# Fused adaptive FFN pair: another order of the first tiles, agg weights placed by GpSimd, and the last tile's last product in two halves

**Trace summary.** The page is one execution under the profiler, slowest core; times in us unless marked ns, Lnnn a source line. Parts: engine busy times, 40 slices in busy tenths (PEclk is TensorE's granted clock), DMA queues, the critical chain, the costliest instruction groups (busy, mean ns, idle before and its releaser), DMA issues.

```text
span 129.9 us, 4301 instructions
## 1 busy us (share of the span) xinstructions
PE 115.2 (89%) x1754; PEld 76.5 (59%) x1754; DVE 77.4 (60%) x186; ACT 43.5 (33%) x85; POOL 68.7 (53%) x97
## 2 busy tenths in 40 slices
PE   4907999998499799998999999999999997999960
PEld 1401654763257477765757776877777685578740
DVE  6222068882983299129938873993887399546431
ACT  0400506247702741554144316304331630331100
POOL 6960004751983357703880884487088448755510
PEclk9975556999955999999999999999999999999999
DMA  1899999995999910925675932505132240222222
GB/s 48 216 214 305 209 244 200 200 208 156 227 213 231 227 27 8 282 49 172 156 230 135 272 105 78 161 5 163 47 122 82 84 161 0 81 81 81 81 86 81
DMA packets 11234, 18.60 MB, mean 143 GB/s; under 512 B 1608, under 2 KB 2504, under 8 KB 11216
## 3 DMA queue, kind: packets, MB, share of 16 engines
q1 hardware_dynamic: 10416, 17.66, 51.5%
q10 hardware_dynamic: 512, 0.62, 2.3%
q0 software_dynamic: 288, 0.06, 0.3%
HBM read 14.12 MB, written 4.19 MB: 141 GB/s over the span
## 4 chain that ended last, share of the span: by engine, by line
PE 74%; DVE 6%; DMA 6%; issue 5%; ACT 4%; SPq 2%; DVEq 0%; ACTq 0%
PE ps L355 23%; PE ps L400 11%; PE ps L403 10%; PE ps L392 10%; PE ps L385 8%; DMA cond_w_raw<-in_L_cond_c_weight_dram 6%; PE ps L377 3%; DVE res L631 2%; ACT xq L737 2%; ACT ysb L731 2%; PE ps L329 2%; PE ps L343 2%; PE ps L280 1%; PE ps L304 1%; SPq L195 1%
## 5 line engine op out<-in xcount | busy, mean ns | idle before, releaser
L355 PE MATMUL ps<-xs,conv_st 32*32 32x256 f32 x1280 | 32.4, 445 | 1.7 <-ACT ysb L731 1.7
L835 POOL TENSOR_TENSOR x<-xr,delta 128x512 f32<-128x512 f32 x16 | 18.6, 1165 | 27.8 <-DVE delta L616 27.8
L841 POOL TENSOR_TENSOR z_lo<-z,z_hi 128x512 fp32r<-128x512 f32 x16 | 20.4, 1275 | 5.7 <-ACT z_hi L743 4.6
L355 PEld LDWEIGHTS ps<-xs,conv_st 32*32 32x32 f32 x1280 | 17.3, 110 | 10.2 <-issue 5.2
L586 DVE TENSOR_REDUCE row_max<-ysb 128x2 f32<-128x512 f32 x16 | 10.8, 679 | 18.6 <-ACT ysb L731 18.6
L743 ACT ACTIVATE z_hi<-z 128x512 fp32r<-128x512 f32 x16 | 10.1, 631 | 34.7 <-DVE z L624 34.7
L400 PE MATMUL ps<-sign,z_hi 128*128 128x512 f32 x64 | 18.7, 414 | 1.8 <-DVE res L631 1.7
L392 PEld LDWEIGHTS ps<-mix,x 128*128 128x128 f32 x128 | 17.5, 200 | 2.5 <-issue 0.4
L385 PE MATMUL ps<-wq,xq 128*128 128x512 f16 x64 | 16.6, 381 | 1.5 <-ACT xq L737 1.2
L392 PE MATMUL ps<-mix,x 128*128 128x128 f32 x128 | 17.9, 285 | 0.0
L403 PE MATMUL ps<-sign,z_lo 128*128 128x512 f32 x64 | 17.3, 392 | 0.0
(11 more groups left out here) (104 smaller groups left out, 93.3 us busy)
## 6 DMA issues: line engine op xcount, KB each, us to landing
xs<-in_x_dram SPq DMA_DIRECT2D x30, 256.0 KB, 5.2
xr<-in_x_dram SPq DMA_DIRECT2D x16, 256.0 KB, 3.8
out_dram<-res SPq DMA_DIRECT2D x16, 256.0 KB, 2.0
q_raw<-in_L_ffn_weight_dram SPq DMA_DIRECT2D x4, 256.0 KB, 6.0
xs<-in_x_dram ACTq DMA_DIRECT2D x2, 256.0 KB, 7.0
sign_raw<-in_L_ffn_kernel_dram SPq DMA_DIRECT2D x1, 256.0 KB, 8.0
w_sb<-in_L_cond_W_dram ACTq DMA_DIRECT2D x1, 64.0 KB, 3.7
w_sb<-in_L_cond_W_dram SPq DMA_DIRECT2D x1, 64.0 KB, 6.6
```

The source lines that it names most:

```text
L355: mm = pe.matmul(Y[r][C * j:C * (j + 1), HL * qs[0]:HL * (qs[-1] + 1)], conv_st[C * r:C * (r + 1), m].rearrange("k o p -> k (o p)"), xs[C ...
L835: nc.gpsimd.tensor_tensor(x1[:, t % NX1, :], xr[:, t % 4, :], delta[:, t % 2, :], ALU.add)\
L841: nc.gpsimd.tensor_tensor(z_lo[:, t % NH, :], z[:, t % 2, :], z_hi[:, t % NH, :].bitcast(F32), ALU.subtract)\
```

**Old kernel.**

| what | value |
|---|---|
| device time, median of 3 runs | 133.8 us (132.2 to 134.32) |
| the profiled execution's own time | 131.44 us |
| its span, first to last instruction | 129.9 us |
| PE busy | 115.2 us, 89% of the span |
| DVE / POOL / ACT busy | 77.4 / 68.7 / 43.5 us |
| mean granted PE clock | 0.921 of full speed |
| PE's part of the chain that ended last | 74% |

**Task.**

```python
# layer 0: grouped convolution with a condition, then an int8-quantised product
y  = conv1d(x, conv_w, padding=4, groups=4) + (cond @ cond_w.T)[:, :, None] + fside[None, :, None]
a  = max|y| over columns / 127;  yq = round(y / a)          # per sample and channel
w  = max|W|  over columns / 127;  wq = round(W / w)
x1 = x + ((yq @ wq.T) * a * w).astype(float16)
# layer 1: a mixture of eight 32x32 matrices per sample, then a product with signs
h   = gelu(gelu(cond @ W0 + b0) @ W1 + b1);  att = softmax(h @ W2 + b2)
z   = einsum("boi,bih->boh", einsum("bk,koi->boi", att, mix_w), x1) + (att @ mix_b)[:, :, None]
out = x1 + scale * (z @ (2 * kernel - 1))
```

**Change tried.** The diff touches four places.

- **The first loads.** `cond_w_raw` and `w1_sb` are issued on ACT's queue, ahead of ACT's two loads of `x`, not on SP's behind its loads of `x`. SP's four loads of the weight matrix (`load_q`) wait for tile 0's `x`, not for `w1`. The convolution's weights are turned by five transposes of all 128 rows in place of ten, and copied out of PSUM by four smaller reductions in place of two. Warm-up matmuls are 11, 3, 2 in place of 11, 2, 4.
- **From the first phase to the loop.** ACT no longer writes blocks of `mix`; it copies all 64 rows that POOL needs to `agg_sb`, ahead of `quantised(0)`, and POOL places eight blocks in place of four. POOL makes `sign` in two halves, each behind a `first_sum`. The second pair's convolution stands in the loop as one piece of five steps. `mix_tile(0)` stands behind it, and the four `spread_bias` go into other banks: one ahead of that convolution, three in round `t` = 4. The wait for the last of them stands ahead of `ffn1_tile(0)`. `QTURN` exchanges two banks.
- **The last pair's scales.** `scales(14, 2)` stands on DVE right behind `maxima(15)` in round 14, ahead of `dequantise(12)`; before it stood in round 15.
- **The last tile's end.** `ffn1_last(15)` writes its product in two halves of 256 columns into banks TURN and ACC, so it doesn't wait for `result(14)` to read FIN; two `result_half` and two `store_half` follow.

```diff
-    WARM = (11, 2, 4, 0)
+    WARM = (11, 3, 2)
...
-        QTURN = [ACC, TURN, ACC, TURN]
+        QTURN = [TURN, ACC, TURN, ACC]
+        SPREAD = [Z, FIN, FIN, FIN]
+        LAST = [TURN, ACC]
...
+            def store_half(t, h):
+                half = slice(HL * h, HL * (h + 1))
+                sp.wait_ge(res_ready, t + 1 + h)
+                sp.dma_start(out_rows[P * t:P * (t + 1), half], res[:, t % 4, half]).then_inc(stored[t % 4], 16)
...
-            sp.dma_start(w1_sb[:], w1).then_inc(w1_in, 16)
-            sp.dma_start(cond_w_raw[:], cond_w).then_inc(cond_w_in, 16)
+            sp.wait_ge(x_in[0][0][0], 32)
             load_q(0)
             load_q(1)
-            sp.wait_ge(w1_in, 16)
             load_q(2)
+            sp.wait_ge(x_in[0][0][1], 32)
             load_q(3)
-            sp.wait_ge(x_in[0][0][1], 32)
             load_x(2, 0)
+            sp.wait_ge(q_in[0], 16)
             load_x(2, 1)
...
-            def spread_bias(n, last_turn):
+            def spread_bias(n):
 
                 pe.wait_ge(aggb_rows, 32)
                 pe.wait_ge(consts_set, 3)
-                if n == 0:
-                    pe.wait_ge(agg_copied, 3)
-                else:
-                    pe.wait_ge(xq_ready, last_turn + 1)
-                pe.matmul(FIN if n == 0 else TURN, ones_r[:], aggb_row[:, 512 * n:512 * (n + 1)], start=True, stop=True).then_inc(bc_mm, 1)
+                need(pe, bc_copied, n)
+                pe.matmul(SPREAD[n], ones_r[:], aggb_row[:, 512 * n:512 * (n + 1)], start=True, stop=True).then_inc(bc_mm, 1)
...
+            def ffn1_last(t):
+
+                pe.wait_ge(hi_ready, t + 1)
+                pe.wait_ge(xq_ready, t + 1)
+                pe.wait_ge(delta_ready, t + 1)
+                for h in range(2):
+                    for c in range(LC):
+                        pe.matmul(LAST[h][:, 0:HL], z_hi[:, t % NH, P * c:P * (c + 1)],
+                                  sign[:, c, HL * h:HL * (h + 1)], start=(c == 0), stop=False)
+                pe.wait_ge(lo_ready, t + 1)
+                for h in range(2):
+                    for c in range(LC):
+                        mm = pe.matmul(LAST[h][:, 0:HL], z_lo[:, t % NH, P * c:P * (c + 1)],
+                                       sign[:, c, HL * h:HL * (h + 1)], start=False, stop=(c == LC - 1))
+                    mm.then_inc(ffn1_done, 1)
...
-            pe.wait_ge(agg_copied, 3)
-            pe.wait_ge(agg_spread, NB)
-            conv_inputs(1, [0])
-            for m in range(MS - 2):
-                conv_step(1, [0], m)
-            spread_bias(0, 1)
-            mix_tile(0)
-            conv_step(1, [0], MS - 2)
-            conv_step(1, [0], MS - 1).then_inc(conv_done, 1)
+            spread_bias(0)
+            pe.wait_ge(agg_copied, 2)
+            pe.wait_ge(agg_spread, 2 * NB)
             for t in range(4, NT + 5):
-                if t % 2 == 0 and 4 < t < NT:
+                if t % 2 == 0 and t < NT:
                     conv(t // 4, [t // 2 % 2])
+                if t == 4:
+                    spread_bias(1)
+                    mix_tile(0)
                 if 2 <= t - 2 < NT:
                     turn_tile(t - 2)
+                if t == 4:
+                    spread_bias(2)
                 if t == 5:
-                    pe.wait_ge(bc_copied, 1)
-                    pe.wait_ge(sign_ready, 1)
+                    pe.wait_ge(bc_copied, 4)
+                    pe.wait_ge(sign_ready, 2)
...
-                if t in (5, 6, 7):
-                    spread_bias(t - 4, t - 2)
...
+                if t == 4:
+                    spread_bias(3)
...
-                if t % 2 == 1 and t < NT:
+                if t % 2 == 1 and t < NT - 1:
                     scales(t - 1, 2)
...
                 if t % 2 == 0 and t < NT:
                     maxima(t + 1)
+                if t == NT - 2:
+                    scales(t, 2)
                 if 2 <= t - 2 < NT:
                     dequantise(t - 2)
+            result_half(NT - 1, 0)
+            result_half(NT - 1, 1)
...
+            act.dma_start(cond_w_raw[:], cond_w).then_inc(cond_w_in, 16)
+            act.dma_start(w1_sb[:], w1).then_inc(w1_in, 16)
...
-                for b in range(NB):
-                    last = act.activation(mix_block(b, 1), agg_block(b, 1), ACT.Copy)
-                last.then_inc(agg_copied, 1)
...
+            for ol in range(2):
+                for b in range(NB):
+                    need(pool, agg_spread, NB * ol + b)
+                    nc.gpsimd.tensor_copy(mix_block(b, ol), agg_block(b, ol, agg_sb)).then_inc(agg_spread, 1)
```

74 lines of the change are left out of this document (42 added, 32 removed).

**Outcome.** The kernel now needs 3.7% less time.

The changed kernel takes 127.75 us (median of 5 runs, 126.05 to 128.04), the kernel before beside it 133.8 (5 runs, 131.5 to 137.13): a ratio of 0.9632, 95% interval 0.9521 to 0.9743. The forecast was 128.0, range 126.6 to 132.6. In a later comparison the same two kernels took 128.92 and 131.34 us, a ratio of 0.978, interval 0.9706 to 0.9855, so that a gain of 2% is not certain from it; why the gain was smaller there is a subject of the experiments. The ratios leave out disturbed runs, the medians don't.

What follows compares the result with a forecast made beforehand. The steady loop was taken as bound by PE at full clock, with gains only ahead of and behind it. Terms -1.5 - 1.1 - 1.3 - 1.5 + 0.8 - 1.2 = -5.8 us, from 133.8 to 128.0; range 126.6 to 132.6.

Steps and rivals of the forecast that it cites:

- half speed after 35 us: Sign that the forecast is wrong: PE's clock row showing half speed (1.2 GHz) after 35 us.
- First loads, -1.5: Start of kernel: `cond_w_raw` no longer lands last, first convolution starts near 10.3 us, not 11.95; bounds 0 and -2.6 us.
- the better bound: First loads: -2.6 us, if SP's waiting weight loads leave the DMA engines to `x`.
- the rival built on it: First loads: `cond_w_raw` lands no sooner, since ACT's and SP's packets share engines; term 0, total 129.5 us; chance 0.08.
- The wait ahead of the second pair, -1.1: Before the second pair's convolution: block copies leave ACT, PE starts near 34.1, not 35.22 us; bounds +0.3 and -1.66.
- Round 4 with 5, -1.3: Rounds 4 and 5: 14.1 us in place of 15.37, if the clock stays full.
- The new wait: Round 4: `ffn0_tile(2)` waits for `xq(2)` behind `high_part(0)` on ACT; PE idles 1.8 us, bounds 1.3 and 2.3.
- the rival of 0.23: Round 4: the clock falls in the new wait, +2.7 us, total 130.7 us; chance 0.23.
- Round 6 with 7, -1.5: Rounds 6 and 7: two spreads leave, a normal period of 11.53 us for 13.02; bounds -0.9 and -1.5.
- The last pair's scales, +0.8: Near the end: scales delay `delta(12)` by 2.0 us, so `ffn0_tile(14)` starts 0.8 us later; bounds +0.2 and +1.6.
- the rivals with round 16: Clock falls in tile 14's transpose wait: alone 131.4 us, chance 0.10; lasting longer, with round 4's fall, 137.5, chance 0.07.
- The last tile in halves, -1.2: Last tile: the 0.94 us wait goes, half-size `result` saves 0.35, halved matmuls cost 0.1 us (bounds 0 and +0.7).

**Why the prediction was right, and where it was not.**

The total was right, 128.0 for 127.75, and each mechanism but one was at work; the sum held because errors cancelled. In the table above, round 4 with 5 came out 1.9 us worse than forecast and the time around the span 0.6 worse; all other terms together came out 2.1 better. The prediction itself named half speed after 35 us as a sign that it is wrong, and the changed kernel's clock row shows it, from 39.60 to 43.01 us: in its mechanism the prediction was wrong there.

*First loads, -1.5.* Measured: -2.16 in the two profiles; the first convolution starts at 9.72 to 10.28 us in the profiles of the two changed-kernel measurements, so 1.6 to 2.2 us sooner. The queue position of `cond_w_raw` is worth 1.5 to 2.1 us, shown by putting it back. The prediction took the other half of the edit, the held `q` loads, only as the better bound; it is a condition. Without it the move would have lost 1.6 us against before (13.48 for 11.88): beside three `q` loads `x` takes 9.25 us, not 5.51. On the Trainium skill's rule (page "DMA: Bandwidth & Descriptors", section "Issuing engines are not separate DMA queues"), that DMAs started by any engine interleave on the same 16 engines and that issuing on several saves only the sequencer's time: the 256 KB `x` agrees with the first half (5.51 us, or 9.25 with three `q` loads beside it, issued by another engine). The 16 KB load doesn't agree with the second: behind 512 KB of SP's queue it takes 6.84 us and lands at 10.13, third on ACT's queue, issued 1.24 us sooner, it takes 4.7 and lands at 6.75, and 4.7 also with the three `q` loads beside it. So the rival built on it fell.

*The wait ahead of the second pair, -1.1.* Measured: -1.31 for the whole stretch, DVE's copies last, POOL done before. The wait alone is shown by the run with the copies alone, 0.57 for 1.66: -1.09, as forecast. The rest of the -1.31 is not shown to come from the edit: the same stretch takes 22.03 to 24.48 us in the two profiles of the changed kernel, by how long the clock stands at half in it (10.2 and 13.7 us).

*Round 4 with 5, -1.3: the failed step.* The new wait came out as worked out, 1.80 us on `xq` behind `z_hi`. What failed is the comparison "together 14.1 against 15.37, if the clock stays full". It set a full-clock sum beside a half-clock measurement. At full clock the order of before takes 12.60 and 12.69 us, the new one 14.34: the edit itself costs 1.7 us in these two rounds, and only beside a row with 6.82 us of half clock in it did it look like a gain. Nor did the clock stay up; the rival of 0.23 came in, at 1.57 us in place of 2.7. Of profiles with that wait five of six show the fall at its end, from 0.06 us before it to 0.40 after (both of the changed kernel, and three experiments); of the five in which it is filled or shortened, none. In the five with a fall the wait begins 11.5 to 11.9 us after the clock has risen, in the one without 10.4. Of the profiles with the wait filled or shortened only two have its place as late (11.7 and 11.8, both with `xq` first), and the clock stays up there. So the wait is needed for that fall as far as these profiles go, but it is not enough. The cure was on ACT: with `xq(2)` first the two rounds take 12.9 to 13.1 us.

*Round 6 with 7, -1.5.* Measured -1.67: 11.35 for 13.02, both at full clock, and 11.33 to 11.54 in the other profiles with the new order. The 0.17 more is the period that was taken for normal, 11.53: it is the first of the three periods of the kernel before, and the next two took 11.36 and 11.33. With the term above, rounds 4 to 7 at full clock are 12.60 + 13.00 (62.82 - 49.82, in the run with the copies alone) = 25.6 before, and 14.34 + 11.35 = 25.7 after: at full clock the new order of these rounds gained nothing by itself. With `xq(2)` first it is 24.2 to 24.4.

*The last pair's scales, +0.8.* Measured +0.45, by the comparison and by putting them back. `delta` 1.89 us later (2.0 expected) and `rounded` 1.46 (1.5) are as worked out. Too large was only what of it reaches PE: the waits for `res` and `xq` of 0.36 and 0.32 us lie inside it now. The clock did not fall there, and neither of the rivals with round 16 happened.

*The last tile in halves, -1.2.* Measured -1.67 by undoing it: 1.12 up to the end of the last product, of which the wait is 0.94, and 0.55, not 0.35, behind it. The sixteen halves take as long as eight wholes (2.07 from 119.12 to 121.19, against 2.09 from 121.75 to 123.84 in the run with the last tile whole), so the 0.1 taken for them was nothing.

*Not in the sum:* the 0.61 us around the span. In its runs the changed kernel has 2.08 to 2.22 us there and the kernel before 1.44 to 1.6 in most; with the first loads alone it is 1.70 to 1.78, with the copies alone mostly 1.45 to 1.5, with the changed kernel's last tile whole 1.72 to 2.91. No view shows what lies in it, and no run was made to find it: open.

*The range.* By the bounds given, its lower end would be 128.0 less 1.1 (first loads) and 0.5 (the wait of round 4), 126.4, not 126.6; nothing hangs on it.

*The size of the result.* At 17 us of half clock the change takes 3.5 us of span (129.0 to about 125.5, one run at 126.8) and, with the 0.6 around it, 2.9 us of time. The 6.05 between the first medians are more than that. The probable reason is that the runs of before that stood there had a longer time at half clock: the profiled one has 20.5 us, against a median of 18 in the later comparisons; for the others the clock is not on record. The later ratio, 0.978, with a clock for every run, is the better measure of the change; the forecast of 128.0 was met with some luck in which runs of before it was counted from.

**What to carry to other kernels.**

Before a stretch's time is compared with a sum, read the granted clock of that stretch: a gain worked out at full clock against a row at half clock is the clock's, and an edit can lose work there and still seem to win. An engine's in-order queue moves a wait: whoever puts work earlier on one engine should look for the eviction that now stands behind it on another, and swap two lines there first (here -1.24 us in the two rounds). A small load that something waits for belongs on a queue with nothing large ahead of it, and large loads that nothing needs yet have to be held until those that are needed have landed; each half alone gained nothing here (first convolution at 11.80 and 13.48 us, against 11.88 before and 9.72 with both).
